# One local attention stack in one block, its MLP inside the attention's ticks, and softplus by the roots of its cubic

### What is the reference?

```
dt = jax.nn.softplus(jnp.einsum('blr,dr->bld', dt, dt_proj_w) + dt_proj_b)     # first; the second is alike
...
def attn_layer(x, Wqkv, qs, ksc, Wo):
    q, k, v = jnp.split(x @ Wqkv, 3, -1)          # then by heads
    q = l2norm(q) * qs
    k = l2norm(k) * ksc
    q = q * cos * scale + rotate_half(q) * sin * scale
    k = k * cos * inv + rotate_half(k) * sin * inv
    return local_attention(q, k, v) @ Wo
def ffn_layer(x, g, bln, W1, b1, W2, b2):
    xn = (x - mu) / jnp.sqrt(var + 1e-05) * g + bln
    a, gate = jnp.split(xn @ W1 + b1, 2, -1)
    return a * jax.nn.gelu(gate, approximate=False) @ W2 + b2
for i in range(6):
    x = attn_layer(shift_tokens(x), ...) + x
    x = ffn_layer(shift_tokens(x), ...) + x
```

### What was edited?

Softplus: the cubic `c0 + c1 z + c2 z^2 + c3 z^3` is written as lead * (z + root) * ((z + middle)^2 + rest). ScalarE takes the square of z + middle with a bias (a sixth operation), VectorE needs two steps and one for the sum.

The stack: all six layers and four sequences are 24 steps of one list of 80 units in one block, so that a layer's first groups are projected while the layer before is still in its last units. The MLP of a step is cut into six pieces (mean, variance, three pairs of up products, down), which stand in the first two quarters after values of the four ticks behind the step's last unit; it uses the two score banks. The next layer's weights are loaded and split in the ticks. The value ring has 2 buffers instead of 3, the transposed weights 1 instead of 2; the output's projection and transposes stand a quarter earlier in the tick. After the Gelu pieces the table of Ln and Exp is loaded again, twice for each step.

```diff
+def softplus_fit():
+
+    z0 = (1 / 3) ** 2
+    fit = np.polynomial.Chebyshev.interpolate(
+        lambda z: np.arctanh(np.sqrt(np.maximum(z, 1e-9))) / np.sqrt(np.maximum(z, 1e-9)), 3, domain=[0, z0])
+    coef = [float(v) / 4 ** i for i, v in enumerate(fit.convert(kind=np.polynomial.Polynomial).coef)]
+    roots = np.roots(coef[::-1])
+    real, pair = roots[np.argmin(np.abs(roots.imag))].real, roots[np.argmax(roots.imag)]
+    return coef[3], -float(real), -float(pair.real), float(pair.imag) ** 2
...
+                    def quadratic(n):
+                        act.wait_ge(s2_in, n + 1)
+                        nc.scalar.activation(e[:, n % RING, :], s2[:, n % RING, :], ACT.Square, bias=middle[:, 0:1]).then_inc(w4_in, 1)
...
                     def polynomial(n):
-                        z, acc = s2[:, n % RING, :], q[:, n % RING, :]
+                        here = (slice(None), n % RING, slice(None))
                         dve.wait_ge(s2_in, n + 1)
-                        nc.vector.tensor_scalar(acc, z, c3, None, ALU.mult).then_inc(q_in, 1)
-                        for step, (c, by) in enumerate(((c2, z), (c1, z), (c0, s[:, n % RING, :]))):
-                            dve.wait_ge(q_in, n * Q + step + 1)
-                            nc.vector.scalar_tensor_tensor(acc, acc, c, by, ALU.add, ALU.mult).then_inc(q_in, 1)
-                        dve.wait_ge(q_in, (n + 1) * Q)
+                        nc.vector.scalar_tensor_tensor(q[here], s2[here], root, s[here], ALU.add, ALU.mult).then_inc(q_in, 1)
+                        dve.wait_ge(q_in, 2 * n + 1)
+                        dve.wait_ge(w4_in, n + 1)
+                        nc.vector.scalar_tensor_tensor(q[here], e[here], rest, q[here], ALU.add, ALU.mult).then_inc(q_in, 1)
+                        dve.wait_ge(q_in, 2 * (n + 1))
                         dve.wait_ge(pos_in, n + 1)
-                        nc.vector.tensor_tensor(dt[:, n % nblk, chunk(n // nblk)], pos[:, n % RING, :], acc, ALU.add).then_inc(dt_in, 1)
+                        nc.vector.scalar_tensor_tensor(dt[:, n % nblk, chunk(n // nblk)], q[here], lead, pos[here], ALU.mult, ALU.add).then_inc(dt_in, 1)
 
...
-def grouped_attention(chip, tag, t, heads, window, n_q, sems, first_mask, loads):
+def local_pipeline(chip, tag, depth, heads, window, n_last):
...
+    LAG, AHEAD, VRING, GRING, NORMS, QUARTERS = 4, 2, 2, 5, 3, 4
...
+    steps = [(l, b) for l in range(depth) for b in range(BATCH)]
+    units = [(s, u) for s, (l, _) in enumerate(steps) for u in range(len(cuts[l][0]))]
...
+    MLP_PLACES = (0, 1, 3, 4, 5, 6)
+    mlp_at = {}
+    for s in range(NS):
+        for m, p in enumerate(MLP_PLACES):
+            mlp_at.setdefault((first_unit[s + 1] + 2 + p // 2, p % 2), []).append((m, s))
+    mlp_order = sorted(mlp_at)
+    mlp_before = lambda place: max((p for p in mlp_order if p < place), default=None)
+    layout_at = {first_unit[s + 1] + 2: s for s in range(NS)}
+    fill_at = {first_unit[s] - 3: s for s in range(1, NS)}
+    END = NU + 6
...
-            through_A += [("o", n - 2)] * (k == 2 and 2 <= n)
-        through_T += [("o", n - 1, i) for i in range(2) if 1 <= n <= NU]
+            through_A += [("o", n - 2)] * (k == 1 and 2 <= n < NU + 2)
+            through_T += [("o", n - 1, i) for i in range(2) if k == 2 and 1 <= n <= NU]
...
+    splits_at = {}
+    for l in range(1, depth):
+        at = layer_start[l] - 3
+        splits_at.setdefault((at, 2), []).extend((l, c) for c in range(PARTS))
+        splits_at.setdefault((at, 3), []).extend((l, c) for c in range(PARTS, 2 * PARTS))
+        splits_at.setdefault((at + 1, 3), []).extend((l, c) for c in range(2 * PARTS, CHUNKS))
+    scale_at = {layer_start[l] - 4: l for l in range(1, depth)}
...
+                if n == layer_start[l] + 5:
+                    sp.wait_ge(w_low_in, CHUNKS * (l + 1))
+                    if l + 1 < depth:
+                        need(sp, wo_ps, layer_start[l])
+                        need(sp, t2_in, last_group[layer_start[l] - 1] if l else 0)
+                        need(sp, tab_in, l)
+                        load_layer(l + 1)
+                    else:
...
+            def mlp_consumed(place):
+                for m, s in mlp_at[place] if place else []:
+                    if m == 0:
+                        pe.wait_ge(centred, s + 1)
+                    if m == 1:
+                        pe.wait_ge(logged, s + 1)
+                    if m == 2:
+                        pe.wait_ge(g_in, HB * s + 2)
+                    if m == 3:
+                        pe.wait_ge(g_in, HB * s + 3)
+                        pe.wait_ge(hid_in, HB * s + 1)
+                    if m == 4:
+                        pe.wait_ge(hid_in, HB * s + 3)
+                    if m == 5:
+                        pe.wait_ge(out_in, s + 1)
+
...
                 need(pe, less_in, 2 * n)
+                mlp_consumed(mlp_before((n, 0)))
...
+            def up(bank, s, j, gate):
+                return nc.tensor.matmul(S[bank][:, 0:width(s)], w1[:, HB * gate + j, :], xn[:, 0:width(s)], start=True, stop=True)
+
+            def mlp(n, half):
+                if (n, half) not in mlp_at:
+                    return
+                need(pe, less_in, 2 * min(n + 1, NU))
+                mlp_consumed(mlp_before((n, half)))
+                for m, s in mlp_at[n, half]:
+                    if m == 0:
+                        pe.wait_ge(moved_a, s + 1)
+                        pe.wait_ge(moved_d, s + 1)
+                        nc.tensor.matmul(S[1][:, 0:width(s)], chip.mean_mat[:, :], hs[:, 0:width(s)], start=True, stop=True).then_inc(mean_ps, 1)
+                    if m == 1:
+                        pe.wait_ge(squared, s + 1)
+                        nc.tensor.matmul(S[1][:, 0:width(s)], chip.mean_mat[:, :], xsq[:, 0:width(s)], start=True, stop=True).then_inc(var_ps, 1)
+                    if m == 2:
+                        pe.wait_ge(normed, s + 1)
+                        pe.wait_ge(w1_in, 16 * (layer_of(s) + 1))
+                        up(0, s, 0, 1)
+                        up(1, s, 1, 1).then_inc(up_ps, 1)
+                    if m == 3:
+                        up(0, s, 2, 1)
+                        up(1, s, 0, 0).then_inc(up_ps, 1)
+                    if m == 4:
+                        up(0, s, 1, 0)
+                        up(1, s, 2, 0).then_inc(up_ps, 1)
+                    if m == 5:
+                        pe.wait_ge(hid_in, HB * (s + 1))
+                        pe.wait_ge(w2_in, 16 * (layer_of(s) + 1))
+                        for j in range(HB):
+                            mm = nc.tensor.matmul(S[0][:, 0:width(s)], w2[:, j, :], hid[:, j, 0:width(s)], start=j == 0, stop=j == HB - 1)
+                        mm.then_inc(down_ps, 1)
...
                             values(u, k - 1)
+                        mlp(n, k - 1)
                     if k == 1 and 1 <= n <= NU:
                         mix(n - 1)
-                    if k == 2 and n >= 2:
+                    if k == 1 and 2 <= n < NU + 2:
                         project_out(n - 2)
-                if 1 <= n <= NU:
-                    turn_outputs(n - 1)
+                    if k == 2 and 1 <= n <= NU:
+                        turn_outputs(n - 1)
 
...
                 act.wait_ge(pt_ps, 2 * n + i + 1)
-                need(act, av_ps, n - 1)
-                nc.scalar.activation(pT[:, n % 2, i * HALF_PAIRS:(i + 1) * HALF_PAIRS, 0:rows(n)],
+                need(act, av_ps, n)
+                nc.scalar.activation(pT[:, i * HALF_PAIRS:(i + 1) * HALF_PAIRS, 0:rows(n)],
                                      by_pair(T[place_T["p", n, i] % 2], rows(n)), ACT.Copy).then_inc(pt_in, 1)
...
+            def gate(s, j, bank):
+                act.wait_ge(up_ps, 3 * s + (2 if j == 2 else 1))
+                need(act, hid_in, HB * (s - 1) + j + 1)
+                nc.scalar.activation(ge[:, j, 0:width(s)], S[bank][:, 0:width(s)], ACT.Gelu,
+                                     bias=vec[:, layer_of(s), B1 + HB + j:B1 + HB + j + 1]).then_inc(g_in, 1)
+
+            def mlp(n, half):
+                for m, s in mlp_at.get((n, half), []):
+                    w = slice(0, width(s))
+                    if m == 0:
+                        act.wait_ge(centred, s + 1)
+                        need(act, scaled, s)
+                        nc.scalar.activation(xsq[:, w], xc[:, w], ACT.Square).then_inc(squared, 1)
+                    if m == 1:
+                        act.wait_ge(var_ps, s + 1)
+                        nc.scalar.activation(rstd[:, w], S[1][:, w], ACT.Ln, bias=chip.eps[:, 0:1]).then_inc(logged, 1)
+                        act.wait_ge(logged, s + 1)
+                        nc.scalar.activation(rstd[:, w], rstd[:, w], ACT.Exp, scale=-0.5).then_inc(rstd_in, 1)
+                    if m == 2:
+                        gate(s, 0, 0)
+                        gate(s, 1, 1)
+                        nc.scalar.preload_act_table_set(LN_EXP)
+                    if m == 3:
```

(45 more changed lines are left out.)

### What does the profiler show before the change?

How to read it: one execution, slowest core, us unless ns; L and a number is a source line. 1 busy time by engine, 2 the same in 40 slices (tenths; PEclk the granted TensorE clock), 3 DMA queues, 4 the chain that set the end, 5 groups by cost and what they waited for, 6 DMA issues and landing times. The chain is left out here.

```text
span 4745.0 us, 81895 instructions; the slowest of 8 cores (4676.8 to 4745.0 us)
## 1 busy us (share of the span) xinstructions
PE 3591.9 (76%) x29828; PEld 2081.6 (44%) x29828; DVE 3002.9 (63%) x4670; ACT 2170.8 (46%) x4338; POOL 2270.0 (48%) x2071
## 2 busy tenths in 40 slices
PE   6577778776787559857688788787877878786977
PEld 2122224231222236523366476464655656354555
DVE  5999971458996664455575674664747575366643
ACT  3544442135554126610365565564655555311655
POOL 0599950006992117504375474562737465024633
PEclk7588897786777669967799899897998989876877
DMA  1122210002220000030132122121322212100000
GB/s 42 37 71 71 71 44 15 9 3 69 98 101 24 0 20 1 10 125 27 55 96 93 50 87 83 57 89 56 102 76 79 91 55 78 37 0 24 1 20 3
DMA packets 107023, 245.72 MB, mean 52 GB/s; under 512 B 20071, under 2 KB 36655, under 8 KB 104450
## 3 DMA queue, kind: packets, MB, share of 16 engines
q1 hardware_dynamic: 105666, 237.35, 15.5%
q0 software_dynamic: 960, 3.15, 0.2%
HBM read 189.58 MB, written 50.86 MB: 51 GB/s over the span
## 5 line engine op out<-in xcount | busy, mean ns | idle before, releaser
L3084 POOL TENSOR_TENSOR L_ffn_l_t<-L_ffn_l_t 128x512 f32<-128x512 f32 x328 | 418.9, 1277 | 470.3 <-DVE L_ffn_l_t L3125 468.0
L485 PE MATMUL L_attn_Y<-L_attn_hC,ident 128*128 128x512 f32 x768 | 506.6, 764 | 39.0 <-POOL L_attn_hC L563 32.8
L3123 DVE TENSOR_TENSOR L_ffn_l_t<-L_ffn_l_A,w_L_ffn_tabs 128x512 f32<-128x512 f32 x328 | 225.4, 687 | 212.9 <-ACT L_ffn_l_sq L2989 212.3
L505 ACT ACTIVATE L_attn_dA<-L_attn_dt,L_attn_A 128x512 f32<-128x512 f32 x384 | 256.9, 688 | 224.6 <-DVE L_attn_h L644 220.9
L3095 POOL TENSOR_TENSOR L_ffn_l_t<-L_ffn_l_t,L_ffn_l_rn 128x512 f32<-128x512 f32 x328 | 345.6, 1054 | 24.3
L2989 ACT ACTIVATE L_ffn_l_sq<-L_ffn_l_A 128x512 f32<-128x512 f32 x328 | 195.7, 597 | 347.5 <-PE L_ffn_l_A L2879 338.7
L2879 PE MATMUL L_ffn_l_A<-L_ffn_w_high,L_ffn_h_high 128*128 128x512 f32 x496 | 258.9, 522 | 124.8 <-DVE L_ffn_h_low L3160 67.0
L556 POOL TENSOR_TENSOR L_attn_dBx<-L_attn_dtx,L_attn_Bs 128x512 f32<-128x512 f32 x256 | 319.3, 1280 | 6.2 <-DVE L_attn_h L644 6.0
L474 PE MATMUL L_attn_Cb<-L_attn_parts,L_attn_pick 64*128 64x512 f32 x256 | 152.4, 595 | 177.8 <-DVE L_attn_hC L654 131.4
L2900 PE MATMUL L_ffn_l_T<-ident,L_ffn_l_t 128*128 128x128 f32 x1312 | 219.1, 295 | 54.6 <-POOL L_ffn_l_t L3095 54.6
L474 PEld LDWEIGHTS L_attn_Cb<-L_attn_parts,L_attn_pick 64*128 64x128 f32 x256 | 55.6, 217 | 443.9 <-DVE L_attn_hC L654 369.7
(11 more groups left out here) (437 smaller groups left out, 9285.7 us busy)
## 6 DMA issues: line engine op xcount, KB each, us to landing
L_ffn_l_vs<-L_ffn_vd SPq DMA_DIRECT2D x552, 128.0 KB
L_attn_Bs<-L_attn_Brows SPq DMA_DIRECT2D x128, 512.0 KB, 3.7
L_ffn_vd<-L_ffn_l_vn SPq DMA_DIRECT2D x64, 512.0 KB, 2.6
w_L_ffn_wqkv<-in_L_ffn_wqkv SPq DMA_DIRECT2D x6, 1536.0 KB, 6.3
w_L_ffn_wo<-in_L_ffn_wo SPq DMA_DIRECT2D x6, 512.0 KB, 6.9
w_L_ffn_tabs<-in_L_ffn_tabs SPq DMA_DIRECT2D x6, 512.0 KB, 7.9
w_L_ffn_w<-in_L_ffn_w SPq DMA_DIRECT2D x8, 384.0 KB, 3.0
L_ffn_vd<-L_ffn_l_vn SPq DMA_DIRECT2D x8, 384.0 KB, 3.0
```

The lines of the kernel that those rows point to most:

```text
L485: nc.tensor.matmul(Y[o][:, half(s)], chip.ident[:, :], hC[:, k % HC, :], start=state(s) == 0, stop=state(s) == NS - 1).then_inc(Y_ps, 1)
L505: nc.scalar.activation(dA[k % DA][:, :], dt[:, o, span(s)], ACT.Exp, scale=A[:, o, state(s):state(s) + 1]).then_inc(dA_in, 1)
L3084: nc.gpsimd.tensor_tensor(here, here, t2[:, g % 2, :, :, :], ALU.add).then_inc(sum_in, 1)
L3123: nc.vector.tensor_tensor(t1[:, g % GRING, :, :, :], x, table(0), ALU.mult).then_inc(t1_in, 1)
```

### How long did it take before?

| what | us |
|---|---|
| timed runs | 4710.45, 4878.23, 4894.18 (median 4878.23) |
| the profiled execution, its own time | 4746.89 |
| span of its slowest core | 4745.0 (cores: 4676.8 to 4745.0) |
| busy in the span: TensorE matmul / VectorE / ScalarE / GpSimd | 3591.9 / 3002.9 / 2170.8 / 2270.0 |
| the touched stack, from its first load to its last operation | 2298 to 4078 of the span |
| softplus of the first and of the second state space layer | about 110 to 180, and 1075 to 1118 |

### Faster or slower?

The kernel now needs 3.4% less time.

The kernel is faster: 0.9656 of the time before (95% interval 0.9578 to 0.9735), 4634.88 us as the median of all runs (4546.97 to 4690.99) beside 4797.92. The ratio compares undisturbed runs; the medians also hold runs in which the cores of one die had a lower granted clock. The profiled execution took 4584.2 us, beside 4746.89 before.

A forecast was written before the change was run, and what follows sets the result against it. TensorE was taken to bound the joined stack, and ScalarE the softplus slots. The profiled 4747 us less 150 to 170 (stack 150, softplus about 10) gave 4580 us, range 4470 to 4730.

The forecast's parts named there:

- the stack's gain: First local stack: a gain of 150 us, from 1780 to 1630 us; 235 or about 75 at other TensorE shares.
- a busy share of 88%: TensorE in the joined stack: its 1400 us of work stays and, at the steady stretch's 88%, needs 1590 us.
- the two ends: Joined stack: about 20 us for the first loads and 20 for the last MLP, added to 1590 us.
- The forecast's high end, 235 us: Joined stack: if the MLP fills gaps that are chain waits (60.7 us in 200), TensorE may reach 93%, gaining 235 us.
- The reason behind it: Joined stack: TensorE, busy 175.73 of 200 us, is near its limit and has hardly any room; ScalarE and VectorE have room.
- The table loads: Joined stack: some seventy more, with small steps and in-order waits, could stall TensorE at 84%; the gain is then about 75 us.
- The way to slower: Stack ticks: waits for MLP pieces and two-buffer values grow ticks from 16 to over 22.5 us; kernel near 4860; slower 0.05.
- the 185 that the forecast had for them: Stack: five of six pipeline fills and drains, about 35 to 40 us each, are removed, about 185 us.
- Softplus: Softplus stages: VectorE goes from six operations to four; ScalarE bounds a slot at about 3.8 us, not 4.3; about 10 us over 24 slots.

### Why was the prediction right, and where a step of it missed?

In this section a group is 128 tokens x 512 columns of q or k, a tick is one pass of the attention's loop (80 in the stack, about four groups each), and the frame is all that the joined stack does in a tick but the MLP. Where the kernel after is set beside a kernel with something left out or added, it is a form of it in which only a constant column of softplus is made in another way (4511.77 us profiled).

**The main cause.** The kernel before ran six layers as twelve blocks, and a gain of 153 us came from running them as one. The new softplus gave 24 us more. The 153 us can be cut in two parts. With the MLP left out, the joined stack took 1425 to 1447 us on the eight cores. The old stack took 1807 us on the same measure, of which its six MLP stretches and block ends were 270 us (49, 52, 48, 38, 43 and 40); without them it is 1537. So about 100 us come from the layers no longer filling and emptying the pipeline, less what the new frame costs. The MLP inside the ticks costs 218 us (4511.77 us with it and 4293.8 without, profiled), where its own stretches cost 270: about 52 us. The two parts are cut from the same stretches, so it is no proof that they add up. The 218 us are measured by leaving the work out; the 270 are read from the trace and were not taken out by a run, and the 100 are what is left.

**The size of the stack's gain was right, in part by luck.** It was forecast at 150 us (75 to 235) and came out at 153; the sum was 4580 us, and the profiled execution took 4584.2. It was found by dividing TensorE's 1400 us of work, held to be fixed, by a busy share of 88%, with 40 us for the two ends. The share that came out is lower: 83% over the whole stretch on core 2, 85% in its ticks. But the work was not fixed either. The same 23731 matmuls kept TensorE busy for 1407 us before and 1366 after, at a granted clock of 0.90 and then 0.93. With 1407 us at the measured share the stretch would be about 1704 us and the gain about 103 (an estimate from these rows); the two misses about cancelled. The forecast's high end, 235 us, counted 60.7 us of waits in 200 us of the old stack as gaps to be filled. Those were ScalarE's waits for TensorE's projections; TensorE itself stood idle for 24 us there.

**The reason behind it was only half right.** The forecast took TensorE as the limit of a tick. Its work does count. With the MLP's up products issued twice, TensorE was busy for 52 us more in the ticks of core 3, and they took 38 us longer; the whole kernel took 48 us longer. But it is not the only limit. In the kernel after, core 0 was granted a TensorE clock of 0.79 from 3100 to 3820 us while core 2 had 0.95; in that time core 0 finished 143 groups and core 2 147, so 3% fewer at a 17% lower clock. All work in that time and the sums of the groups, core 0 and then core 2 (the second line of each pair: GpSimd's busy time and count, clock, DMA share, GB/s):

```profile
3100.00:3820.00 720.00, 650.73 (x10441) 507.34 (x10446) 503.85 (x794) 480.37 (x918) 433.48 (x415) 0.79 0.26 80
...
3100.00:3820.00 720.00, 182.14 (x143) 0.79 0.26 80
```
```profile
3100.00:3820.00 720.00, 610.25 (x10831) 465.87 (x10829) 521.84 (x825) 494.61 (x957) 451.81 (x431) 0.95 0.26 83
...
3100.00:3820.00 720.00, 189.87 (x147) 0.95 0.26 83
```

For a group TensorE was busy for 4.55 us on core 0 and 4.15 on core 2, 0.40 more, and the group took 0.14 us longer (5.03 and 4.90). The rest came out of TensorE's waits. And taking work from ScalarE alone, the table loads, made the kernel 59 us faster. The reading that fits is a ring of waits: four engines each follow one fixed order, and none sets the tick alone. It is drawn from work added on TensorE and taken from ScalarE; no run changed VectorE's or GpSimd's work by itself.

**The table loads were named, but not priced.** The forecast had them among what could hold the share down. With Gelu replaced by a function of the other table, so that all 96 loads of 1.28 us (123 us) went, 30 of which the old stack had too, the kernel was 59 us faster. One place where they act can be read: after one of the two Gelu pieces of a step, ScalarE reloads the table ahead of its copy of the transposed outputs (`oT`), and TensorE waits for that bank (41.3 us in 800 with the loads, 10.4 without). In the ticks of core 3 TensorE's idle time fell by 35 us in all; its busy time fell by 34 too, at a granted clock of 0.97 instead of 0.94. In the Trainium skill, the page ScalarE: Activation LUTs, section What ACT_TABLE_LOAD costs, gives 1283 ns for the load and about 1380 ns of drain. The load's 1283 ns agree with every row here. The drain is not seen in these rows, where an operation stands within 0.02 us ahead of a load and behind it (kernel after, timeline of ScalarE on core 3):

```profile
3076.43 0.59 ACT L3191 ACTIVATE L_ffn_vn<-L_ffn_A 128x512 f32<-128x512 f32 x1
3077.04 1.28 ACT L3241 ACT_TABLE_LOAD   x1
3078.33 1.02 ACT L3241 ACTIVATE L_ffn_ge<-L_ffn_S,L_ffn_vec_in 128x362 f32<-128x362 f32 x2
3079.37 1.28 ACT L3259 ACT_TABLE_LOAD   x1
3080.66 1.09 ACT L3213 ACTIVATE L_ffn_oT<-L_ffn_T 128x512 f32<-128x512 f32 x2
```

**The way to slower did not come.** It held that a tick might grow past 22.5 us through the chain of MLP pieces and the shorter rings. A group went from 3.92 to 4.85 us, so a tick of four groups from about 16 to 19.5. The rings alone, cut in the old kernel, left its time (4691.89 and 4707.03 us, beside 4686.37 to 4731.25) and its pace of 51 groups in 200 us as they were.

**A term that was left out.** Even with the MLP left out, a group takes 4.19 us in the new frame, not 3.92. Over 328 groups that is 89 us. So the fills and ends that went are worth about 190 us (an estimate: the 100 us of above and these 89), near the 185 that the forecast had for them, and the new frame took 89 of it back; the forecast had nothing for that. What makes the frame slower is open. The shorter rings did not in the old kernel. What stays are the splits of the next layer's weights and inputs, which used to stand between the layers, and the moved output pieces; no run took them apart. Two things can be read. TensorE's waits moved. In 210 us of the old kernel's second layer (first fence) its transposes of groups and of outputs waited for 1.2 and 2.2 us; in the 1359 us of the joined stack without the MLP (second fence) they waited for 61.3 and 42.7. The wait ahead of the output's projection, 12.6 us in the 210, is 17.7 in the 1359, and for a split of weights TensorE waited only 2.3:

```profile
L2900 PE MATMUL L_ffn_l_T<-ident,L_ffn_l_t 128*128 128x128 f32 x212 | 33.9, 285 | 1.2 <-POOL L_ffn_l_t L3095 1.2
L2949 PE MATMUL L_ffn_l_T<-ident,L_ffn_l_o 128*128 128x128 f32 (+1 forms) x96 | 15.5, 293 | 2.2 <-ACT x L3010 2.0
```
```profile
L3017 PE MATMUL L_ffn_T<-ident,L_ffn_t 128*128 128x128 f32 x1299 | 210.8, 287 | 61.3 <-POOL L_ffn_t L3319 55.8 <-issue 5.5
L3084 PE MATMUL L_ffn_T<-ident,L_ffn_o 128*128 128x128 f32 (+3 forms) x616 | 89.2, 274 | 42.7 <-ACT x L3185 40.6
```

And VectorE's 30 splits of weights take nearly twice as long beside the running GpSimd as they did in the MLP block, before and after:

```profile
L2600 DVE TENSOR_TENSOR L_ffn_w_low<-w_L_ffn_wqkv,L_ffn_w_high 128x512 fp32r<-128x512 f32 x30 | 20.6, 686 | 0.0
```
```profile
L3404 DVE TENSOR_TENSOR L_ffn_w_low<-L_ffn_wqkv_in,L_ffn_w_high 128x512 fp32r<-128x512 f32 x30 | 37.0, 1271 | 10.6 <-ACT L_ffn_w_high L3228 10.6
```

**Softplus was mis-sized.** The forecast was 10 us over 24 slots, from 4.3 to 3.8 us for a slot. The stages gave 24 us, and softplus put alone into the old kernel gave about 26 (ratio 0.9945, 0.9909 to 0.998). The 3.8 us were right; the 4.3 is 69 us over 16 slots, where the 16 starts alone, 15 slots apart, span 68.4. So in the first stage a slot took 4.56 us before and 3.75 after; in the second 4.09 (8 start within 28.6 us) and 3.79. That makes about 14 us. The other 10 came between the last slot's Abs and the step behind the stage, which went from 16.9 to 11.5 us and from 17.7 to 13.4; the forecast had no term for these ends. In the first stage ScalarE stood still before 11 of the 16 slots until VectorE had finished an older one; after, it runs without a gap. ScalarE's timeline, before (core 2) and after (core 0):

```profile
130.84 0.69 ACT L346 ACTIVATE L_attn_e<-L_attn_pd,w_L_attn_dt_b 128x512 f32<-128x512 f32 x1 [2.25 <-DVE L_attn_dt L394]
...
135.69 0.69 ACT L346 ACTIVATE L_attn_e<-L_attn_pd,w_L_attn_dt_b 128x512 f32<-128x512 f32 x1 [1.65 <-DVE L_attn_dt L394]
```
```profile
133.94 0.72 ACT L367 ACTIVATE L_attn_e<-L_attn_s,w_L_attn_middle 128x512 f32<-128x512 f32 x1
134.57 0.67 ACT L353 ACTIVATE L_attn_e<-L_attn_pd,w_L_attn_dt_b 128x512 f32<-128x512 f32 x1
```

### What carries over to other kernels?

When stages that each fill and empty a pipeline are joined, price the joining by the stretches at their ends, and count something for the new frame: here it took back 89 of about 190 us. Price the work that moves inside by what it adds to the ring of waits, and not by the busiest engine alone: the MLP cost 218 us inside where it had cost 270 outside. For the two kinds of work that were tried, the kernel's time changed by about half of the sum of durations: 48 us for 109 of matmuls added, 59 us for 123 of table loads taken away. In both runs TensorE's other work also got shorter, at a higher granted clock, so do not carry the factor over. Look at what stands behind a moved piece in its engine's order: here it was a table load ahead of a copy that frees a bank.

### What did the runs show of the hardware?

- A VectorE operation of 128 x 512 with both inputs in SBUF took 0.69 us alone and 1.64 us when a GpSimd operation ran (softplus), and 1.27 us in the mean for the weight splits inside the ticks, where it had been 0.69. The products of the ticks that have one input in PSUM stayed at 0.69 us in the mean. In the Trainium skill, SBUF — State Buffer, section SBUF: two separate sides, this is an exclusive lock on a shared pair of ports that the one who starts first holds for its whole instruction; the two durations agree with that.
- A TensorE clock of 0.79 instead of 0.95 over 720 us, at the same program, cost 3% of the pace; TensorE's busy share was 90% and 85%.
- The same 22970 matmuls of the ticks kept TensorE busy for 1307 us at a granted clock of 0.94 (kernel after, core 3) and for 1273 us at 0.97 (without the table loads).
